# Gated linear attention rebuilt: values through DRAM, decay in PSUM, products on GpSimd, projections beside the scans

## The edit

The projections of batch b + 1 run beside the scans of batch b, in PSUM banks 6 and 7, with the two low-rank projections in one; only those of the first batch run ahead. The values are projected as they are, copied to SBUF, stored to DRAM, and read back as rows, each broadcast over the keys of its head, one 512 KB transfer for each scan, into a ring of 4. GpSimd multiplies k with the values row, three scans ahead; the ring of states has 8 places instead of 4. ScalarE copies f and q of a batch into PSUM; VectorE scans with f from there. Of the products with q, VectorE does three of each eight (with q from PSUM) and GpSimd five. The head sums run two scans behind. The norm's product goes from VectorE to GpSimd, with the norm's weight multiplied into Wo once; LayerNorm's scale and shift go from VectorE to ScalarE. The rings of values and of states each begin 336 words further on in SBUF than they would otherwise. The diff, cut to its core:

```diff
-        q_s = cut([BATCH, TIME])
-        k_s = cut([BATCH, TIME])
-        f_s = cut([BATCH, TIME])
-        g_s = cut([BATCH, TIME])
-        og = cut([BATCH, TIME])
+        q_s = cut([2, TIME])
+        k_s = cut([2, TIME])
+        f_s = cut([TIME])
+        g_s = cut([2, TIME])
+        og = cut([2, TIME])
+        v_s = cut([2, TIME])
+        cut.at += 336
+        vb = cut([NB, TIME])
+        cut.at += 336
+        kv = cut([NKV, TIME])
         sg = cut([2, CHUNK])
         low = cut([2, CHUNK])
-        sq, rms = sg, low
-        NKV = 4
-        kv = cut([NKV, TIME])
+        sq = cut([2, CHUNK])
+        rms = cut([2, CHUNK])
         nrm = cut([2, CHUNK])
         head_sum = cut([HD, P])
-        Wvv = cut([HD, P])
...
+            for b in range(BATCH):
+                for h in range(HALVES):
+                    half = slice(CHUNK * h, CHUNK * (h + 1))
+                    sp_.wait_ge(sem("v_s"), 2 * b + h + 1)
+                    sp_.dma_start(vrows[b][:, half], v_s[:, b % 2, half]).then_inc(sem(f"got{2 * b + h}"), 16)
+                for h in range(HALVES):
+                    sp_.wait_ge(sem(f"got{2 * b + h}"), 16 * 3)
+                rows_by_v = vrows[b].rearrange("(h v) t -> v h t", v=HD)
+                for v in range(HD):
+                    n = HD * b + v
+                    if n >= NB:
+                        sp_.wait_ge(sem("scan_in"), SCANS + n + 1 - NB)
+                    sp_.dma_start(vb[:, n % NB, :], rows_by_v[v].unsqueeze(1).to_broadcast([HEADS, HD, TIME]))\
+                        .then_inc(sem(f"row_in{n % NB}"), 16)
...
-            def gla(b, first):
-                for v in range(HD):
-                    hold(pool, sem("kv_scan"), HD * b + v + 1)
-                    pool.tensor_tensor(kv[:, v % NKV, :], q_s[:, ds(b, 1), :].rearrange("p a t -> p (a t)"), kv[:, v % NKV, :],
-                                       ALU.mult).then_inc(sem("qS"), 1)
-
-            repeat(pool, BATCH, gla)
+            def product(n):
+                b, v = n // HD, n % HD
+                pool.wait_ge(sem(f"row_in{n % NB}"), 16 * (SCANS // NB + 2 + n // NB))
+                if v == 0:
+                    pool.wait_ge(sem("kq"), 4 * b + 2)
+                if n >= NKV:
+                    pool.wait_ge(sem("scan_sum"), SCANS + n + 1 - NKV)
+                pool.tensor_tensor(kv[:, n % NKV, :], k_s[:, b % 2, :], vb[:, n % NB, :], ALU.mult).then_inc(sem("scan_in"), 1)
+
+            def query_term(n):
+                if n % HD == 0:
+                    pool.wait_ge(sem("kq"), 4 * (n // HD + 1))
+                pool.wait_ge(sem("scan"), SCANS + n + 1)
+                pool.tensor_tensor(kv[:, n % NKV, :], kv[:, n % NKV, :], q_s[:, n // HD % 2, :], ALU.mult).then_inc(sem("term_pool"), 1)
+
+            def heads(y):
+                for h in range(HALVES):
+                    pool.wait_ge(sem("rms"), 2 * y + h + 1)
+                    if y:
+                        pool.wait_ge(sem("a_out"), 2 * (y - 1) + h + 1)
+                    pool.tensor_tensor(nrm[:, h, :], og[:, y % 2, CHUNK * h:CHUNK * (h + 1)], rms[:, h, :], ALU.mult)\
+                        .then_inc(sem("nrm"), 1)
+
+            for n in range(LEAD):
+                product(n)
+            for n in range(HD * BATCH):
+                b, v = n // HD, n % HD
+                if n + LEAD < HD * BATCH:
+                    product(n + LEAD)
+                if v in BY_POOL:
+                    query_term(n)
+                if v == 5 and b in (1, 2):
+                    heads(b - 1)
+                if v == 4 and b == 3:
+                    heads(2)
+            heads(3)
...
+            def forget_bank(b):
+                act.wait_ge(sem("fg"), 4 * b + 2)
+                if b:
+                    act.wait_ge(sem("scan"), SCANS + HD * b)
+                act.activation(pbank(0, 2), f_s, ACT.Copy).then_inc(sem("f_bank"), 1)
+
+            def query_bank(b):
+                act.wait_ge(sem("kq"), 4 * (b + 1))
+                if b:
+                    act.wait_ge(sem("term_dve"), SCANS // 2 + len(BY_DVE) * b)
+                act.activation(pbank(2, 2), q_s[:, b % 2, :], ACT.Copy).then_inc(sem("q_bank"), 1)
...
+            gla_in(0)
+            sigmoid_kq(0, 0)
+            sigmoid_kq(0, 1)
+            sigmoid_f(0)
+            forget_bank(0)
+            sigmoid_g(0)
+            query_bank(0)
             for b in range(BATCH):
-                act.wait_ge(sem("og"), b + 1)
-                for h in range(HALVES):
-                    act.activation(sq[:, h, :], og[:, b, CHUNK * h:CHUNK * (h + 1)], ACT.Square).then_inc(sem("sq"), 1)
-                for h in range(HALVES):
-                    v = 2 * b + h
-                    act.wait_ge(sem("ms"), v + 1)
-                    if v:
-                        act.wait_ge(sem("rms"), v)
-                    act.activation(rms[:, 0, :], pbank(6), ACT.Ln, bias=eps[:, :]).then_inc(sem("rms0"), 1)
-                    act.wait_ge(sem("rms0"), v + 1)
-                    if v:
-                        act.wait_ge(sem("nrm"), v)
-                    act.activation(rms[:, 1, :], rms[:, 0, :], ACT.Exp, scale=-0.5).then_inc(sem("rms"), 1)
-                for h in range(HALVES):
-                    ln_scale(5, 2 * b + h)
-                    ln_copies(5, b, h, 6)
+                if b + 1 < BATCH:
+                    gla_in(b + 1)
+                    sigmoid_kq(b + 1, 0)
+                    if b:
+                        squares(b - 1)
+                    sigmoid_kq(b + 1, 1)
+                    sigmoid_f(b + 1)
+                    sigmoid_g(b + 1)
+                else:
+                    squares(b - 1)
+                if b:
+                    root(b - 1)
+                if b >= 2:
+                    both(ln_place, b - 2)
+                if b == 3:
+                    both(ln_turned, b - 2)
+                if b:
+                    for h in range(HALVES):
+                        ln_scale(5, 2 * (b - 1) + h)
+                if b + 1 < BATCH:
+                    forget_bank(b + 1)
+                if b == 2:
+                    both(ln_turned, b - 2)
+                if b + 1 < BATCH:
+                    query_bank(b + 1)
...
+            def scan(n):
+                b, v = n // HD, n % HD
+                if v == 0:
+                    dve.wait_ge(sem("f_bank"), b + 1)
+                dve.wait_ge(sem("scan_in"), SCANS + n + 1)
+                dve.tensor_tensor_scan(kv[:, n % NKV, :], pbank(0, 2), kv[:, n % NKV, :], 0.0, ALU.mult, ALU.add)\
+                    .then_inc(sem("scan"), 1)
+
+            def query_term(n):
+                dve.wait_ge(sem("scan"), SCANS + n + 1)
+                dve.wait_ge(sem("q_bank"), n // HD + 1)
+                dve.tensor_tensor(kv[:, n % NKV, :], kv[:, n % NKV, :], pbank(2, 2), ALU.mult).then_inc(sem("term_dve"), 1)
...
-                kb, fb = k_s[:, b, :], f_s[:, b, :]
-                for v in range(HD):
-                    n = HD * b + v
-                    dve.wait_ge(sem("vb"), n + 1)
-                    if n >= NKV:
-                        dve.wait_ge(sem("osum"), n + 1 - NKV)
-                    dve.tensor_tensor(kv[:, v % NKV, :], kb, pbank(2 * (v % 2), 2), ALU.mult).then_inc(sem("kv"), 1)
-                    dve.wait_ge(sem("kv"), n + 1)
-                    dve.tensor_tensor_scan(kv[:, v % NKV, :], fb, kv[:, v % NKV, :], 0.0, ALU.mult, ALU.add)\
-                        .then_inc(sem("kv_scan"), 1)
-                    if b:
-                        beside(b - 1, v)
-            for step in range(HD):
-                beside(BATCH - 1, step)
+                n = HD * b
+                scan(n)
+                if b >= 2:
+                    ln_shift(2 * b - 4)
+                    ln_shift(2 * b - 3)
+                scan(n + 1)
+                scan(n + 2)
+                if b:
+                    gated(b - 1)
+                if b + 1 < BATCH:
+                    silu_kq(b + 1, 0)
+                scan(n + 3)
+                query_term(n + 2)
+                if b + 1 < BATCH:
+                    silu_kq(b + 1, 1)
+                scan(n + 4)
+                scan(n + 5)
+                query_term(n + 4)
+                scan(n + 6)
+                if b:
+                    attended(2 * b - 2)
+                    attended(2 * b - 1)
+                scan(n + 7)
+                query_term(n + 6)
+            ln_shift(4)
+            ln_shift(5)
+            gated(3)
+            for h in range(HALVES):
+                attended(6 + h)
+                ln_shift(6 + h)
...
+            def sum_heads(n):
                 b, v = n // HD, n % HD
-                if n + 2 < HD * BATCH:
-                    values(n + 2, (n + 2) // HD, (n + 2) % HD)
-                pe.wait_ge(sem("qS"), n + 1)
+                if v in BY_DVE:
+                    pe.wait_ge(sem("term_dve"), SCANS // 2 + len(BY_DVE) * b + BY_DVE.index(v) + 1)
+                else:
```

(266 more changed lines are left out.)

80 lines of the change are left out of this document (45 added, 35 removed).

## The computation

```python
q = silu(x @ Wq); k = silu(x @ Wk); v = x @ Wv      # (4, 1024, 16, 8) each
f = sigmoid(x @ Wf1 @ Wf2)
def step(S, qkvf):                                   # S: (4, 16, 8, 8)
    S = ft[..., :, None] * S + kt[..., :, None] * vt[..., None, :]
    return S, einsum('bhk,bhkv->bhv', qt * SCALE, S)
o = scan(step, 0, ...)                               # over 1024 steps
og = o * sigmoid(x @ Wg1 @ Wg2)
og = og * rsqrt(mean(og * og, per head) + EPS)
return (og * norm_weight) @ Wo
```

## Where the time went without the edit

| what | value |
|---|---|
| median of 3 runs | 2463.59 us (2462.93 to 2463.97) |
| profiled execution, its span | 2458.44 us, 2456.6 us |
| busy: TensorE, VectorE, ScalarE, GpSimd | 81%, 68%, 41%, 49% |
| mean granted TensorE clock | 0.94 |
| product of k or q with its sigmoid on VectorE, 128x512 (line 1306) | 0.69 us |
| residual add and LayerNorm statistics of 512 tokens on VectorE (lines 1332 to 917), GpSimd idle | 2.4 us (1896.22 to 1898.62) |
| add on 128x4 in those statistics (line 909): GpSimd idle, GpSimd at work | 0.17 us, 0.99 us |
| one 512 KB broadcast of a row of the selective scan, issue to landing | 4.0 us |

### Profiler output for the unedited kernel

One profiled execution on the slowest core, in us unless ns is written; L12 is line 12 of the kernel. 1 busy time (PEld: TensorE's weight loads), 2 busy tenths in 40 slices (PEclk: granted clock), 3 DMA queues, 4 the chain that ended last, 5 costly groups with the idle time before them and its releaser, 6 DMA issues.

```text
span 2456.6 us, 23578 instructions
## 1 busy us (share of the span) xinstructions
PE 2000.1 (81%) x6512; PEld 977.1 (40%) x6512; DVE 1674.0 (68%) x2139; ACT 1014.6 (41%) x1509; POOL 1195.4 (49%) x744
## 2 busy tenths in 40 slices
PE   3089676888887408959999999989876999989998
PEld 3057522333333406754444444432333344444443
DVE  6023487999998602349999476654997899956554
ACT  3222186555554412225555534424011555553332
POOL 1735104999998273519999000001433799920000
PEclk9999896999999758979999999989998999999999
DMA  9323283555443112332000000000000300000000
GB/s 175 103 81 99 90 135 107 174 174 177 172 172 135 35 50 79 97 103 64 0 0 0 1 1 0 0 9 0 0 0 0 86 0 0 0 1 5 9 9 13
DMA packets 117314, 144.55 MB, mean 59 GB/s; under 512 B 10883, under 2 KB 90062, under 8 KB 117111
## 3 DMA queue, kind: packets, MB, share of 16 engines
q1 hardware_dynamic: 109046, 127.34, 19.0%
q0 software_dynamic: 8192, 16.30, 2.0%
HBM read 108.11 MB, written 36.06 MB: 59 GB/s over the span
## 4 chain that ended last, share of the span: by engine, by line
PE 52%; issue 18%; DVE 14%; POOL 9%; ACT 4%; SPq 2%; DMA 1%; POOLq 0%; DVEq 0%; ACTq 0%
PE ps L1699 9%; PE ps L1672 9%; PE ps L1428 5%; POOL arena L517 5%; PE ps L1628 5%; PE ps L1438 4%; PE ps L1618 4%; PE ps L1554 4%; PE ps L1673 2%; SPq L355 2%; POOL arena L496 2%; DVE arena L1148 2%; DVE arena L1362 1%; DVE stage L928 1%; PE ps L1619 1%
## 5 line engine op out<-in xcount | busy, mean ns | idle before, releaser
L549 POOL TENSOR_TENSOR arena<-arena 128x1024 f32<-128x1024 f32 x32 | 76.3, 2383 | 454.2 <-DVE arena L1362 454.2
L525 POOL TENSOR_TENSOR arena<-arena 128x1024 f32<-128x1024 f32 x128 | 244.7, 1912 | 91.7 <-DVE arena L1195 87.1
L1618 PE MATMUL ps<-c_phiT,arena 128*128 128x512 f32 x512 | 266.5, 603 | 7.8 <-ACT arena L737 6.6
L1672 PE MATMUL ps<-XT,c_phiT 128*128 (+1 forms) x512 | 261.8, 593 | 0.0
L1628 PE MATMUL ps<-arena 128*128 128x512 f32 x512 | 241.2, 594 | 5.7 <-POOL arena L517 5.7
L517 POOL TENSOR_TENSOR arena<-arena 128x1024 f32<-128x1024 f32 x128 | 244.6, 1912 | 0.0
L491 POOL TENSOR_TENSOR arena<-XT,arena 128x1024 f32<-128x1024 f32 x86 | 170.2, 2001 | 139.4 <-DMA arena<-input_gates 139.4
L1699 PE MATMUL ps<-arena 128*128 128x512 f32 x512 | 226.0, 600 | 11.1 <-DVE arena L1261 11.1
L1261 DVE TENSOR_TENSOR arena<-arena 128x4096 f32<-128x4096 f32 x32 | 140.2, 4422 | 120.5 <-ACT arena L817 120.5
L751 ACT ACTIVATE arena<-ps 128x1024 f32<-128x1024 f32 x128 | 131.1, 1024 | 214.5 <-PE ps L1619 214.5
L810 ACT ACTIVATE arena<-ps,c_phi_bc 128x512 f32<-128x512 f32 x256 | 174.7, 687 | 90.8 <-PE ps L1673 90.6
(11 more groups left out here) (220 smaller groups left out, 3639.1 us busy)
## 6 DMA issues: line engine op xcount, KB each, us to landing
arena<-input_gates SPq DMA_DIRECT2D x128, 512.0 KB, 4.0
slot_inputs<-zero SPq DMA_DIRECT2D x2, 4128.0 KB, 36.9
arena<-slot_inputs SPq DMA_DIRECT2D x32, 258.0 KB
arena<-in_L_ffn_w SPq DMA_DIRECT2D x32, 256.0 KB
token_outputs<-zero SPq DMA_DIRECT2D x2, 4096.0 KB
arena<-token_outputs SPq DMA_DIRECT2D x16, 512.0 KB, 7.4
X<-in_L_attn_x SPq DMA_DIRECT2D x4, 512.0 KB, 6.0
slot_inputs<-XN,arena POOLq DMA_INDIRECT x128
```

Of the source, the lines that this page charges most:

```text
L525: pool.tensor_tensor(Ed[:, r, :].rearrange("p (n q) -> p n q", q=PSLOT), Lc[:, r, :].rearrange("p (n q) -> p n q", q=PSLOT), over(mD[:, r, ...
L1618: pe.matmul(pbank(2 * h + c), xts[:, r // 2, :], phiT[:, at:at + CHUNK], start=True, stop=False)
L1672: pe.matmul(pbank(t % 4), phiT[:, P * t:P * (t + 1)], xt(b, c), start=True, stop=False)
```

## Measured

Change in run time: -3.0%.

The new kernel takes 2388.66 us as the median (2386.93 to 2390.92) against 2463.26 before; the ratio is 0.9698, with a 95% interval of 0.9682 to 0.9715. That is 74.6 us less, against the 66 forecast (2397 us, range 2376 to 2420). The profiled execution's span went from 2456.6 to 2385.1 us.

The account below looks back on a forecast made before the run. It took VectorE to set the pace of the scans, at 36 us a batch. Exposed projections 20, middle 135, tail 27 and held-up operations 6 made 188 us against 254.4, 66 less: 2397 us, range 2376 to 2420.

Parts of the forecast that it names:

- The scan, 2.81 to 2.28 us: VectorE's 32 scans in the gated linear attention stage: with the decay in PSUM, 2.28 us each instead of 2.81.
- The products, off VectorE: Middle part of the stage: the change takes 32 products of 1.2 us from VectorE; GpSimd has 8 a batch.
- Who sets the pace: Middle part: VectorE at 31 us of work a batch, 36 with waits; GpSimd about 29 with the heads, just below.
- 27 and three times 36: Middle part: first batch, with no earlier batch beside it, about 27 us, the other three 36 each, together 135.
- 135 + 6 us: Middle part of 135 us for four batches, plus 6 for small VectorE operations held up by a busy GpSimd.
- Ahead of the first scan: Start of the stage: only the first batch's projections stay exposed, with the values' trip through DRAM, about 20 us.
- The tail: End of the stage: grows from 19 to about 27 us, as last query term, sum and heads follow the last scan.
- Held-up small operations: Small VectorE operations in the stage, held up by a busy GpSimd, may cost 6 us more.
- The way to the other side: Products wait for rows from DRAM without overlap: 7 us a scan, stage 271 us, kernel 2480 us; slower given 0.04.

## Afterwards

### Why the prediction was right

The kernel became 74.6 us faster, from 2463.26 to 2388.66 us, all of it in the gated linear attention stage, by two causes of about equal size. Projections of all four batches stood ahead of the first scan, and now those of one do: the wait ahead of the first scan fell from 52.7 to 14.9 us, and with the projections of the other three batches left out the kernel takes only 3.4 us less, hardly more than the noise, so hiding them is nearly free. And the stretch of the 32 scans, up to the last gate, fell from 183.0 to 147.9 us. This gain rests on the scan's decay in PSUM, which lets VectorE and GpSimd work at the same time: with the decay back in SBUF the stretch took 200.5 us. Several operations also left VectorE for GpSimd and ScalarE; of these only the products of k and the values were put back in a run, with the query terms going to GpSimd in exchange, and that cost 16 us.

- **The scan, 2.81 to 2.28 us.** Forecast from the selective scan's 2.28, measured 2.278 beside a GpSimd busy for 84% of the time. With the decay back in SBUF and nothing else changed, scans took 3.7 to 3.9 us on average, GpSimd's operations 3.2 to 3.6 instead of 2.35, and the kernel 2443.2 us, 54.5 more; a scan there beside an idle GpSimd took 2.28. These 54.5 us are more than the whole gain of the middle: the new arrangement gives GpSimd 52 large operations instead of 32, and without the decay in PSUM most of the gain is lost. The Trainium skill says in SBUF — State Buffer, "Who interferes with whom", that a VectorE instruction with two SBUF inputs contends with a GpSimd instruction that reads SBUF, while one with at most one SBUF input does not; this case's traces agree: beside GpSimd's work the scan with one SBUF input took 2.28 us and the scan with two up to 4.4 us, and the scan with two took 2.28 where GpSimd was idle.
- **The products, off VectorE.** They are worth 16 us where the decay lies in PSUM: back on VectorE, with all query terms on GpSimd, the kernel took 2404.9 us. With the decay in SBUF they are worth nothing: 2439.6 us with the products on VectorE, 2443.2 with them on GpSimd. The two edits are no independent terms of a sum.
- **Who sets the pace: wrong.** The prediction had VectorE set the pace of the middle, at 36 us a batch with its waits, and GpSimd at 29, "just below". GpSimd's operations were mis-sized at 2.0 to 2.2 us, read from the selective scan of an earlier block. They take 2.35, so that a batch costs GpSimd 13 x 2.35 + 2.5 for the heads = 33 us, against VectorE's 31 of work. With VectorE's 12 query terms given to GpSimd the kernel took 2411.4 us, 22.7 more, although VectorE lost 14 us of work; with the projections of three batches left out, TensorE had 31 us less to do in the middle and VectorE 9, GpSimd as much as before, and the middle became only 3.6 us shorter. Still GpSimd doesn't work throughout: it waited 18.7 us for scans, which VectorE had not made because it stood 14.1 us at residual adds, behind GpSimd's heads (the norm's products), and 8.7 us at two gates. The two engines hold each other up where two batches meet. The trace of the kernel before had the better length for GpSimd's operation, in the same stage, at its multiplication with q:

```profile
L549 POOL TENSOR_TENSOR arena<-arena 128x1024 f32<-128x1024 f32 x32 | 76.3, 2383 | 454.2 <-DVE arena L1362 454.2
```

- **The batches are not alike, and the sum was lucky.** First scan to first scan of the next batch takes 25.6, 44.8 and 42.2 us (1669.31, 1694.95, 1739.79, 1781.96), and the last batch 30.3 to the end of its last scan (1812.26), where 27 and three times 36 were forecast. The first batch lets GpSimd fall behind, and the second pays: its gate waits 4.0 us and its first residual add 7.2. Two batches were longer than forecast and the last one shorter, so that the whole middle still came close: 135 + 6 us forecast to the last scan, 143.0 measured.
- **Ahead of the first scan** 20 us were forecast, 14.9 measured: the values' trip through DRAM (first row used at 1666.01) runs beside the projections of k, q and f, which end the wait at 1669.31. **The tail** from the last scan's end was forecast at 27 and measured 23.6 (1812.26 to 1835.82).
- **Held-up small operations** were put at 6 us. In the new trace one add of the statistics means 0.70 us over 8 where the others need 0.16, the shift 0.63, another add 0.30: about 9 us in all.
- **The way to the other side**, rows from DRAM arriving one behind the other at 7 us a scan, did not occur: the 512 KB rows land 4.8 us after issue (median), but GpSimd waited for a row only once, the first.
- **The gaps of 336 words** do nothing: without them 2389.7 us, with GpSimd's products at 2.346 us instead of 2.351.

What stays open is how the 35 us of the middle divide, as the terms interact. No run changed the deeper ring or the later head sums alone, none put LayerNorm's scale and the norm's product, 22.6 us of VectorE's busy time in the old middle, back on VectorE, and none gave the kernel before the decay in PSUM and nothing else. In the old middle VectorE's products also waited 8.8 us for TensorE to spread the values, and this wait is gone.

### What to carry to other kernels

Where VectorE and GpSimd run side by side, look at where VectorE's inputs lie before moving work between the two: with a second input in SBUF they take turns and off-loading gained nothing here, with it in PSUM they overlap. Take the length of the off-loading engine's operation from the same stage (2.35 us here), not from another block (2.0 to 2.2), and count both engines' work per round: here the engine put just below, at 29 us against 36, was the one without room. Work of the next batch went beside this batch's scans almost free (3.4 us), with no part in it for GpSimd, the busiest engine.

### What the hardware showed that was not expected

GpSimd's product of two plain 128x1024 operands in SBUF took 2.35 us in this stage, with the rings moved by 336 words or not, while in the selective scan the same shape takes 2.0 us for one group and 2.0 or 2.36 by turns for the other, and 1.91 in the next stage, where one operand is repeated. What sets this was not found.

A VectorE add on 128x4 can cost as much as a large operation. In the new kernel's timeline the add at 1731.18 was held until GpSimd's second product had ended; first GpSimd's two products, then the add:

```profile
1728.80 4.67 POOL L571 TENSOR_TENSOR arena<-arena 128x1024 f32<-128x1024 f32 x2
```

```profile
1731.18 2.31 DVE L1038 TENSOR_TENSOR ln_s<-stats 128x4 f32<-128x4 f32 x1
```

It ended at 1733.49, with the second product (1733.47), where the same add takes 0.16 us beside an idle GpSimd.
